# A graph layer on one core: which queue loads which quadrant, and in which order

### What is the reference?

```python
h = jnp.maximum(_layernorm(x, axis=-1), 0.0)
A_hat = adj + jnp.eye(adj.shape[0], dtype=adj.dtype)
d_inv_sqrt = jnp.sum(A_hat, axis=1) ** (-0.5)
A_norm = d_inv_sqrt[:, None] * A_hat * d_inv_sqrt[None, :]
out = x + jax.nn.relu(A_norm @ (h @ W.T))
```

### What was edited?

SP loads quadrants 0 and then 2 of every kept load and of every group of x, where it loaded 0 and then 1. ScalarE loads 3 and then 1, where it loaded 2 and then 3. The addresses, the sizes, the semaphores, the waits and the planned order of events stay as they are. The loads of x for the last addition, the stores and the far loads are not touched.

```diff
                     raw_free(sp, e[1])
                     if loads[e[1]][0].kept:
-                        load_quadrants(sp, e[1], (0, 1))
+                        load_quadrants(sp, e[1], (0, 2))
...
-                    nodes_in(sp, xg, e[1], x_in, (0, 1))
+                    nodes_in(sp, xg, e[1], x_in, (0, 2))
...
                     raw_free(act, e[1])
-                    load_quadrants(act, e[1], (2, 3))
+                    load_quadrants(act, e[1], (3, 1))
...
-                    nodes_in(act, xg, e[1], x_in, (2, 3))
+                    nodes_in(act, xg, e[1], x_in, (3, 1))
```

### What does the profiler show before the change?

One profiled execution on the slowest core, in us unless ns is written; L12 is line 12 of the kernel. 1 busy time (PEld: TensorE's weight loads), 2 busy tenths in 40 slices (PEclk: granted clock), 3 DMA queues, 4 the chain that ended last, 5 costly groups with the idle time before them and its releaser, 6 DMA issues.

```text
span 1255.2 us, 10947 instructions
## 1 busy us (share of the span) xinstructions
PE 949.9 (76%) x2305; PEld 421.3 (34%) x2305; DVE 705.6 (56%) x1028; ACT 654.9 (52%) x1809; POOL 79.8 (6%) x135
## 2 busy tenths in 40 slices
PE   0103338399996556779996799699999999888597
PEld 0001113144442222334442343244444444433343
DVE  0331533667774444477764657678688775645621
ACT  7777778677777666777755256670277100000001
POOL 0101101000001011100001110110020000000000
PEclk9957679699998879789997899899999999899799
DMA  9999999999999899999999989999999999878922
GB/s 368 365 349 354 308 371 357 315 296 286 307 303 327 224 344 338 311 324 295 300 310 272 318 243 310 319 302 339 330 305 315 316 264 286 240 211 226 273 74 59
DMA packets 226897, 368.90 MB, mean 294 GB/s; under 512 B 23952, under 2 KB 95760, under 8 KB 226832
## 3 DMA queue, kind: packets, MB, share of 16 engines
q1 hardware_dynamic: 136976, 231.86, 60.5%
q10 hardware_dynamic: 89856, 136.35, 37.4%
HBM read 363.92 MB, written 4.19 MB: 293 GB/s over the span
## 4 chain that ended last, share of the span: by engine, by line
DMA 34%; PE 29%; ACT 13%; issue 10%; DVE 7%; ACTq 6%; SPq 2%; POOL 0%; DVEq 0%; POOLq 0%
DMA raw<-adj 30%; PE acc L798 28%; ACT total L637 7%; DVE pool L685 6%; ACTq L494 5%; ACT raw L637 4%; DMA lower_sums<-x 2%; DMA xg<-x 1%; SPq L494 1%; DMA out<-xg 1%; PE aux L823 1%; SPq L522 1%; ACT S L648 1%; ACTq L522 0%; SPq L561 0%
## 5 line engine op out<-in xcount | busy, mean ns | idle before, releaser
L798 PE MATMUL acc<-pool,S 128*128 128x512 f32 x2048 | 929.6, 615 | 209.2 <-DVE pool L685 154.4
L685 DVE STREAM_TRANSPOSE pool<-raw 128x512 f32<-128x512 f32 (+3 forms) x724 | 613.8, 903 | 324.5 <-DMA raw<-adj 259.5
L798 PEld LDWEIGHTS acc<-pool,S 128*128 128x128 f32 x2048 | 401.3, 198 | 715.5 <-issue 659.1
L637 ACT ACTIVATE total<-raw 128x512 bf16<-128x512 f32 (+3 forms) x716 | 418.8, 586 | 229.8 <-ACT total L637 92.6
L637 ACT ACTIVATE raw<-raw 128x1280 f32<-128x1280 f32 (+7 forms) x116 | 160.4, 1383 | 86.6 <-DMA raw<-adj 59.3
L656 ACT ACTIVATE aux<-aux,factor 128x128 f32<-128x128 f32 x64 | 17.8, 341 | 255.8 <-DVE pool L685 148.0
L637 ACT ACTIVATION_READ_ACCUMULATOR total<-raw 128x1 f32 x716 | 133.7, 187 | 0.0
L584 POOL TENSOR_TENSOR pool<-pool,ident 128x128 f32<-128x128 f32 x64 | 27.1, 455 | 697.3 <-DVE pool L685 697.3
L823 PE MATMUL aux<-wT,total 128*128 128x128 f32 x128 | 20.4, 310 | 34.4 <-DVE total L766 25.5
L813 PE MATMUL aux<-near_sum,same_row 128*32 128x4 f32 x128 | 4.0, 184 | 53.6 <-DVE near_sum L737 53.6
L648 ACT ACTIVATE S<-xg,shift,rstd 128x128 f32<-128x128 f32 x64 | 26.3, 480 | 20.0 <-POOL shift L595 12.6
(11 more groups left out here) (27 smaller groups left out, 76.5 us busy)
## 6 DMA issues: line engine op xcount, KB each, us to landing
raw<-adj SPq DMA_DIRECT2D x436, 256.0 KB
raw<-adj ACTq DMA_DIRECT2D x432, 256.0 KB
raw<-adj SPq DMA_DIRECT2D x28, 768.0 KB
raw<-adj SPq DMA_DIRECT2D x32, 640.0 KB
raw<-adj SPq DMA_DIRECT2D x12, 1024.0 KB
raw<-adj SPq DMA_DIRECT2D x16, 704.0 KB
raw<-adj SPq DMA_DIRECT2D x56, 192.0 KB
raw<-adj ACTq DMA_DIRECT2D x56, 192.0 KB
```

Source lines behind the costliest of these rows:

```text
L637: nc.scalar.activation(to, rows_of(n)[:, u], ACT.Copy, accum_out=sum_home(n)[:, u:u + 1]).then_inc(act_summed, 1)
L685: last = nc.vector.transpose(to, of)
L798: last = nc.tensor.matmul(acc[s["bank"]][:], S[:, j, t, :], pool_t[:, SUB * home + t].rearrange("p m r -> p (m r)"), start=k == s["begin"] ...
```

### How fast was the old version?

| what | value |
|---|---|
| median of 3 runs | 1255.48 us |
| profiled execution | 1257.02 us, span 1255.2 us |
| PE busy | 949.9 us (76%) |
| DVE busy | 705.6 us (56%) |
| ACT busy | 654.9 us (52%) |
| POOL busy | 79.8 us (6%) |
| bytes moved by DMA | 368.90 MB, mean 294 GB/s |
| granted TensorE clock, mean | 0.906 |

### What was expected?

The prediction took waits for kept loads as the bound: adj loads 30% of the last-ending chain, about 377 of 1255.2 us. With zero in step and out-of-step effects about cancelling, it forecast 1256 us, between 1232 and 1280.

### Did it help?

The edit cost 10.2% of the run time.

The changed kernel takes 1388.69 us (median of 4 runs, 1377.93 to 1393.34) against 1257.70 us for the kernel before, measured beside it: the ratio is 1.1019, with a 95% interval from 1.0932 to 1.1107. It is 131 us slower. The profiled execution took 1391.92 us, with a span of 1390.1 us. Runs more than 1.5% above the fastest of the same kernel count as slow and stay out of every ratio in this document.

What follows compares the result with a forecast made beforehand.

Steps and rivals of the forecast that it cites:

- The loads in step cost nothing, and so the sum is zero: Kept loads that both queues start together: still different halves of the partitions, so the same rate and a term of zero.
- Out of step the gains and losses cancel: Kept loads with queues out of step: help and harm about cancel; 3% of 377 us either way would be 11 us.
- Slower, if ScalarE's half trails by one quadrant: 5% on 377 us of loads, 1274 us: Kept loads: both queues crowd one half, 5% more on 377 us, about 1274 us; slower by over 0.5%: chance 0.32.
- The buffers' release sets the pace as much as the transfers: Stretch with buffers freed singly: ScalarE's pairs issue some 3.9 us apart, against 3.5 us for a full load at 299 GB/s.

### Why was the prediction wrong?

The prediction was no change (1256 us, 1232 to 1280); measured were 1388.69 us.

**The main cause.** A kept load, one that TensorE will use, comes as four quadrants of 32 partitions, two from each queue. The runs behave as if quadrants 0 and 1 shared one limit, some 220 GB/s, and 2 and 3 another. In the kernel before, SP's queue writes its kept loads always to the first half of the partitions and ScalarE's always to the second, so whenever both have such work both halves take data, whatever their phase: 365 GB/s from 37 to 46 us. With the change each queue goes back and forth between the halves, and often both are in the same one: 223 GB/s in the same stretch, from the same issues at the same times. With the new order of partitions alone, and the columns of adj read in the old order, the kernel took 1385.30 us (1360.75 to 1400.26); with the new order of reading alone 1255.68 us.

Over the whole kernel the count of each queue's packets against its DMAs gives an estimate of how often the halves coincide: of the 0.2 us slices in which each queue wrote 2 KB packets of one quadrant, both were in one half in none before the change, in 42% (259 of 617 us) with it, and in 65% (414 of 633 us) with ScalarE's order turned; the times rise in the same order. In the changed kernel the slices with both queues in one half moved 242 GB/s, those in different halves 278.

The Trainium skill bears on this: by its page "SBUF — State Buffer", section "Door 1: The DMA port swizzle", partitions 0 to 63 reach only 8 of the 16 ports, as many as 0 to 31 alone, with an asymptote of about 218 GB/s. The trace agrees to within some 2%: one queue that loaded the four quadrants in turn ran at 221 GB/s. That is no limit of the queue: alone, it moved loads over all 128 partitions at 414 GB/s.

**"The loads in step cost nothing, and so the sum is zero."** The prediction set its sum to zero because two queues that start a load together write different halves, as before. This is the step that failed first. It took issues at the same moment for transfers at the same moment. Where the two queues issued together, to the hundredth of a microsecond, SP still had far loads queued ahead of its quadrants, and ScalarE's queue ran almost one quadrant ahead. The lead then lasted, as both queues got equal shares (551 and 556 packets in 9 us). With ScalarE's order turned, quadrant 1 before 3, the same stretch rose from 223 to 305 GB/s and the whole kernel slowed further, to 1461.42 us (1435.57 to 1471.38): it is the phase that decides. By the count of packets, neither order has a phase that holds through the kernel.

**"Out of step the gains and losses cancel."** The prediction put this term at nothing. They do not cancel. The loss was seen: two queues that were mostly in one half moved 39% less than in two halves (223 against 365 GB/s). For the gain, that a queue running alone might do better by changing halves, nothing was found: 1388.69 us, and at least 1435.57 us with ScalarE's order turned, are both far above the kernel before. One queue alone with all four quadrants, in the order 0, 1, 2, 3, ran at 221 GB/s; a queue alone in the changed order was not measured. The asymmetry stood in the change: an arrangement that cannot collide in any phase was given up for one that can.

**"Slower, if ScalarE's half trails by one quadrant: 5% on 377 us of loads, 1274 us."** This rival named the right mechanism, in the main, and was priced far too low. In the opening stretch ScalarE's queue led rather than trailed, and a load there took not 5% longer but 365 / 223 = 1.64 times as long. Nor was the price bounded by the loads' share of the chain. The loads of adj held 0.30 x 1255.2 = 377 us of it before, and 0.57 x 1390.1 = 792 us after, as matmuls that had shared the chain (28%) dropped to 6%. A share of a chain says what ended last at today's speed, not how much of the work can slow down before it does.

**"The buffers' release sets the pace as much as the transfers."** That held before for ScalarE, whose sums of kept loads waited only 39.3 us for the loads of adj; VectorE's transposes already waited 259.5 us for them. It offered no cover, though: the same waits grew to 288.0 and 440.2 us.

**The loads of x,** which the change moved too, are not a cause by themselves: with them alone in the new order the kernel took 1251.61 us, ratio 0.9984 (0.9956 to 1.0013).

**What stays open.** The trace gives packets by queue and not by address, so where each queue stood is an estimate from the order of the packets. By it the queues were apart by about half a quadrant in the changed kernel from 935 to 995 us, in one half for 27 us and in different halves for 23 us of those 60, which fits the 252 GB/s there, between 223 and 365. The short overlaps are not accounted for: in the opening stretch the changed kernel's queues were in different halves for about a fifth of the time and still moved no more than one queue alone, and with ScalarE's order turned 305 GB/s is less than the count gives. What sets the lead anew through the rest of the kernel was not followed.

### What carries over to other kernels?

When loads go into part of the partitions, give each queue a half of its own for good, and do not count on two queues staying in step: equal issue times were not equal transfer times here, where one queue had other loads ahead. Read a DMA's limit from its rate, not from its busy share; both kernels show full DMA engines, at 365 and at 223 GB/s. And when a change can only turn a fixed arrangement into one that depends on timing, price the worst phase at its full rate before calling it even.

### What did the runs show of the hardware?

Two queues writing different halves of the partitions moved 365 GB/s, two that wrote largely the same half 223, and one queue alone, in one half after the other, 221; alone on loads over all 128 partitions, in packets of 6 KB, the same queue moved 414. So two DMAs of 32 partitions each did add up here, by a factor of 1.64. The Trainium skill's page "SBUF — State Buffer", section "Can I just issue two DMAs to hit both halves?", answers its own question with no, at only +6% for two concurrent DMAs, one on each half; here the measurement differs, and the measurement decides: two queues, each with a backlog of DMAs for its own half, moved 365 GB/s. Which parts of adj were read side by side made no difference: 1.0008 (0.9974 to 1.0042).
